# Routing of the first mixture layer in two groups, key splits moved behind it, and the second dense layer interleaved with the attention on both sides

## The diff under test

1. The routing of the first mixture layer is cut into `choose0` (expert choice and gate) and `rank0` (rank by a matmul, slot number), each run for batches 0 to 5 inside the end of the first attention, and for batches 6 and 7 after it. The six scatters of the first group also go into the attention.
2. The splits and stores of the second attention's keys are merged into the experts' stage (from 0.05 to 0.3 of it) instead of standing around the routing. The keys of the fourth attention are shifted from 0.05..0.9 to 0.15..0.95, with four empty steps in each unit.
3. The dense layer of the second layer loses its barrier, and so does the third attention. Its first gate and up blocks are merged into the end of the second attention, the rest into the front of the third one. Its hidden values and its silu values have other places in SBUF.
4. The first query split of each attention whose queries are split alone (the second) goes from POOL to DVE.

```diff
-KEYS1_FIRST = 4
+FFN1 = (11.35, 13.3, -0.95, 1.5, -0.9, 1.4)
+FIRST_GROUP = 6
+KEY_SPACE = 4
...
-            return [kp(0), kp(1), q, kt(0), kt(1), ks, store]
+            return [kp(0), kp(1), q] + [lambda: None] * KEY_SPACE + [kt(0), kt(1), ks, store]
...
     def attention(A, later, before):
-        if A.layer == 2:
-            barrier()
...
             if A.layer == 0 and u == 0:
+                at_group = FIRST_GROUP - 1 + at["end"]
+                streams += [([lambda: choose0(0)], at_group + 0.95, at_group + 0.95),
+                            ([lambda: rank0(0)], at_group + 1.3, at_group + 1.3),
+                            ([lambda b=b: add("scatter", b=b) for b in range(FIRST_GROUP)], at_group + 1.45, at_group + 1.6)]
...
     def moe_capacity():
         barrier()
         for e in (2, 3):
             eload(e, 0)
             eload(e, 1)
-        keys1_ahead(range(KEYS1_FIRST))
-        route(0, take("M"))
+        choose0(1)
+        rank0(1)
         v_last = values_ahead()
-        for b in range(NB):
+        for b in range(FIRST_GROUP, NB):
             add("scatter", b=b)
-        keys1_ahead(range(KEYS1_FIRST, NB))
         add("vscale", last_m=v_last)
...
+        keys1_steps = keys1_ahead()
         keys = keys_ahead()
-        merge((out, 0.0, 1.0), (values_turned(), 0.2, 0.5), (keys, 0.05, 0.9))
+        merge((out, 0.0, 1.0), (values_turned(), 0.2, 0.5), (keys1_steps, 0.05, 0.3), (keys, 0.15, 0.95))
...
+    def ffn1_first():
+        n = len(ffn_blocks(1)[0].widths)
+        return [(gate_up1(0, ch), FFN1[0] + (FFN1[1] - FFN1[0]) * ch / n) for ch in range(n)]
+
+    def ffn1_rest():
+        n = len(ffn_blocks(1)[0].widths)
+        return [(down1(tg, tc), FFN1[2 + tg] + 0.2 * tc) for tg in range(2) for tc in range(4)] \
+            + [(gate_up1(1, ch), FFN1[4] + (FFN1[5] - FFN1[4]) * ch / n) for ch in range(n)]
...
-        before = (moe_capacity, lambda: dense(1), sorted_pairs, sorted_experts)[i]()
+        before = (lambda: moe_capacity() + ffn1_first(), ffn1_rest, sorted_pairs, sorted_experts)[i]()
...
+                elif s.kind == "rank0":
+                    b0, b1 = s.k
+                    dst = m_begin(s.m)[:, 0:(b1 - b0) * 8]
+                    pe.wait_ge(chosen0, s.j + 1)
+                    pe.matmul(dst, lhsT=const("before"), rhs=oh0[:, b0:b1, :], start=True, stop=False)
+                    pe.matmul(dst, lhsT=const("ones"), rhs=rc0[:, b0:b1, :], start=False, stop=True
                               ).then_inc(bank_ready[s.m % BANKS], 1)
...
+                elif s.kind == "split" and s.kind_of == "q" and s.un.u == 0:
+                    link(dve.tensor_copy(high, xn[:, 0, :]))
+                    link(dve.tensor_tensor(tmp[:, 0:256], xn[:, 0, :], high, ALU.subtract))
+                    link(dve.tensor_copy(middle, tmp[:, 0:256]))
+                    dve.tensor_tensor(low, tmp[:, 0:256], middle, ALU.subtract).then_inc(parts_q, 1)
...
                 elif s.kind == "scatter":
-                    if s.b == 0:
-                        pool.wait_ge(routed, 1)
+                    if s.b in (0, FIRST_GROUP):
+                        pool.wait_ge(routed, 1 if s.b == 0 else 2)
                         pool.wait_ge(zero_in, 16 * 4)
```

More of the change, by code:

```diff
@@ L227, in keys_ahead, with keys1_ahead @@
         return out
-    def keys1_ahead(batches):
-        for u in batches:
+    def keys1_ahead():
+        out = []
+        for u in range(NB):
             keys1[u] = Record(A=ATT[1], u=u, k=take("k"))
-            add("split", un=keys1[u], A=ATT[1], kind_of="k1")
-            add("store", un=keys1[u], A=ATT[1], kind_of="k1")
+            out += [lambda u=u: add("split", un=keys1[u], A=ATT[1], kind_of="k1"),
+                    lambda u=u: add("store", un=keys1[u], A=ATT[1], kind_of="k1")]
+        return out
     def values_ahead():
@@ L501, in route, with group0, choose0, rank0 @@
         add("route", layer=layer, m=m, lm=last["lm"], exp_i=take("exp"))
+    def group0(g):
+        return (0, FIRST_GROUP) if g == 0 else (FIRST_GROUP, NB)
+    def choose0(g):
+        add("choose0", lm=last["lm"], exp_i=take("exp"), j=g, k=group0(g))
+    def rank0(g):
+        add("rank0", m=take("M"), j=g, k=group0(g))
     def moe_capacity():
@@ L648, in sorted_pairs, with gate_up1, f, down1 @@
             + [(gather(b), -0.005 if b < 6 else 0.1) for b in range(2, NB)]
+    def gate_up1(tg, ch):
+        blk = ffn_blocks(1)[0]
+        def f():
+            xt = [s for s in steps if s.kind == "xt" and s.xn.b == tg * 4 + 3][-1]
+            assert xt.layer == 1
+            last["T1", tg] = add("gu", layer=1, blk=blk, tg=tg, ch=ch, width=blk.widths[ch], h=tg, m=xt.m,
+                                 n=take("T"), sg=take("sg")).n
+        return f
+    def down1(tg, tc):
+        blk = ffn_blocks(1)[0]
+        def f():
+            s = add("down", layer=1, blk=blk, tg=tg, tc=tc, h=tg, last_T=last["T1", tg], n=take("S"))
+            stats(tg * 4 + tc, s.n)
+            item_free[blk.item] = s.n
+            if tg == 1 and tc == 3:
+                wload(9)
+                wload(10)
+        return f
+    def ffn1_first():
[5 more added lines that the diff above has]
+            + [(gate_up1(1, ch), FFN1[4] + (FFN1[5] - FFN1[4]) * ch / n) for ch in range(n)]
     def dense(layer):
-        if layer == 1:
-            barrier()
         blocks = ffn_blocks(layer)
@@ L657, in down @@
             blk, tg, h, last_T = work
-            final = blk is blocks[-1]
             for tc in range(4):
@@ L661, in down @@
                 s = add("down", layer=layer, blk=blk, tg=tg, tc=tc, h=h, last_T=last_T, x_after=x_after, n=take("S"))
-                if final and layer == 1:
-                    stats(tg * 4 + tc, list(s_count))
             h_free[h] = s.n
             s_last[0] = item_free[blk.item] = s.n
[L666 to L669, removed]
         xt_last = [s.m for s in steps if s.kind == "xt"][-1]
@@ L682, in dense @@
         down(pending)
-        return s_last[0] if layer == 2 else []
+        return s_last[0]
     before = []
@@ L741, in flamingo @@
         minus = arena[:, 16640:16768].bitcast(FP16)
-        Hb = arena[:, 0:8192].rearrange("p (r c n) -> p r c n", r=2, c=8)
         vf = arena[:, 0:2048].rearrange("p (m n) -> p m n", m=2)
@@ L818, in flamingo @@
                               for i in range(5)]
+        ra0, rc0, oh0 = [tmp2[:, 64 * i:64 * (i + 1)].rearrange("p (b e) -> p b e", b=NB) for i in range(3)]
         sg = Pt[:, 0:2, 0:512]
@@ L905, in flamingo @@
         route_pe = sem("route_pe")
-        routed = sem("routed")
+        chosen0, routed = sem("chosen0"), sem("routed")
         zero_in = sem("zero_in")
@@ L927, in flamingo, with hidden, silu_slot @@
         pool_chain = sem("pool_chain")
-        def hidden(layer):
-            return Hb if layer == 1 else Hb2
+        def hidden(layer, h, ch):
+            if layer == 1:
+                at = 6144 * h + 2048 * (ch // 2) + 1024 + 512 * (ch % 2)
+                return arena[:, at:at + 512]
+            return Hb2[:, h % 2, ch, :]
+        def silu_slot(layer, i):
+            return nb_t[:, i % 2, :] if layer == 1 else sg[:, i % 2, :]
         def uses2(i):
@@ L1419, in _ @@
                     dst = m_begin(s.m)
-                    pe.wait_ge(route_pe, 2)
+                    pe.wait_ge(route_pe, 1)
                     pe.matmul(dst[:, 0:128], lhsT=const("before"), rhs=cm[:, :, :], start=True, stop=False)
@@ L1454, in _ @@
                     dst = m_begin(s.m)
-                    pe.wait_ge(route_pe, 3)
+                    pe.wait_ge(route_pe, 2)
                     pe.matmul(dst[:, 0:32], lhsT=const("before"), rhs=oh[:, :, 0:4], start=True, stop=False)
@@ L1542, in _ @@
                     for ch, w in enumerate(s.blk.widths):
-                        ins = pe.matmul(psB[:, s.n % BANKS, 0:256], lhsT=hidden(s.layer)[0:w, s.h % 2, ch, s.tc * P:(s.tc + 1) * P],
+                        ins = pe.matmul(psB[:, s.n % BANKS, 0:256], lhsT=hidden(s.layer, s.h, ch)[0:w, s.tc * P:(s.tc + 1) * P],
                                         rhs=W[0:w, off + ch * 256:off + (ch + 1) * 256], start=(ch == 0), stop=(ch == last))
@@ L1644, in _ @@
                     act.activation(OnT[:, s.c, :], m_slot(s.m), ACT.Copy, scale=scale).then_inc(bank_used[s.m % BANKS], 1)
+                elif s.kind == "choose0":
+                    b0, b1 = s.k
+                    act.wait_ge(route_a, s.exp_i + 1)
+                    act.activation(ra0[:, b0:b1, :], ra0[:, b0:b1, :], ACT.Exp).then_inc(route_b, 1)
                 elif s.kind == "route":
                     act.wait_ge(route_a, s.exp_i + 1)
-                    n = {0: 8, 2: 16, 3: 4}[s.layer]
+                    n = {2: 16, 3: 4}[s.layer]
                     act.activation(ra[:, :, 0:n], ra[:, :, 0:n], ACT.Exp, scale=-1.0 if s.layer == 2 else 1.0
@@ L1703, in _ @@
                     sc = col("gs1", s.ch, w) if s.layer == 1 else 1.0
```

(74 more changed lines are left out.)

## The computation

```python
for i in range(4):
    x = x + tanh(g_xattn[i]) * xattn_i(layernorm(x), ctx)      # 16, 8, 16, 16 heads
    x = x + tanh(g_ffn[i])   * ffn_i(layernorm(x))

# ffn_0: 8 experts, top 1, each with room for 128 of the 1024 tokens
gates = softmax(x @ w_gate); idx1 = argmax(gates); mask1 = one_hot(idx1)
loc = cumsum(mask1, axis=0) - mask1            # rank of a token among its expert's, over ALL tokens in order
mask1 = mask1 * (loc < 128)
h = gelu(dispatched @ w1[e]);  out = h @ w2[e]  # 256 -> 1024 -> 256, combined with the gate

# ffn_1: dense, 256 -> 704 -> 256
hdn = silu((x @ gate_w.T) * gate_s) * ((x @ up_w.T) * up_s)
out = (hdn @ down_w.T) * down_s
```

## Where the time went without the edit

| | |
|---|---|
| median of 3 runs | 1230.61 us (1228.82 to 1235.83) |
| the profiled execution | 1231.18 us, span 1229.4 us |
| TensorE (PE) busy | 951.7 us, 77% |
| VectorE (DVE) busy | 655.6 us, 53% |
| ScalarE (ACT) busy | 438.9 us, 36% |
| GpSimd (POOL) busy | 386.6 us, 31% |
| mean granted TensorE clock | 0.875 |

### Profiler output for the unedited kernel

The page is one execution under the profiler, slowest core; times in us unless marked ns, Lnnn a source line. Parts: engine busy times, 40 slices in busy tenths (PEclk is TensorE's granted clock), DMA queues, the critical chain, the costliest instruction groups (busy, mean ns, idle before and its releaser), DMA issues.

```text
span 1229.4 us, 18893 instructions
## 1 busy us (share of the span) xinstructions
PE 951.7 (77%) x6616; PEld 563.7 (46%) x6616; DVE 655.6 (53%) x1548; ACT 438.9 (36%) x721; POOL 386.6 (31%) x519
## 2 busy tenths in 40 slices
PE   4899973588279899577557953899989998289993
PEld 1455542577234346455326731244444444146562
DVE  5778844143479424277652336978888862311111
ACT  1466651111036420354312410165656666022220
POOL 5223215312443001344122024156565656200002
PEclk9999996788679899799678975599999999589997
DMA  6344515363634000644144832101040001710002
GB/s 181 113 114 149 192 43 202 125 221 124 193 95 122 29 1 1 180 93 103 39 167 130 240 107 79 40 2 40 2 142 3 1 3 36 303 39 22 18 14 78
DMA packets 112700, 116.32 MB, mean 95 GB/s; under 512 B 58824, under 2 KB 102408, under 8 KB 109576
## 3 DMA queue, kind: packets, MB, share of 16 engines
q1 hardware_dynamic: 101760, 96.62, 25.6%
q10 hardware_dynamic: 7776, 10.10, 2.5%
q0 software_dynamic: 3072, 8.39, 2.2%
HBM read 88.17 MB, written 30.67 MB: 97 GB/s over the span
## 4 chain that ended last, share of the span: by engine, by line
PE 56%; DVE 17%; issue 9%; POOL 6%; DMA 5%; ACT 3%; SPq 2%; another core or an unknown queue 1%; POOLq 0%; DVEq 0%; ACTq 0%
PE psT L1179 7%; PE psT L1330 7%; PE psT L1478 6%; PE psB L1294 4%; DVE mxp L1871 4%; PE psO L1362 4%; PE psO L1374 3%; PE psB L1492 3%; DVE mxp L1875 3%; PE psB L1179 3%; PE psB L1300 3%; PE psB L1543 2%; PE psT L1441 2%; PE psB L1519 2%; PE psO L1364 2%
## 5 line engine op out<-in xcount | busy, mean ns | idle before, releaser
L1871 DVE TENSOR_REDUCE mxp<-psB 128x1 f32<-128x512 f32 x256 | 163.8, 684 | 37.3 <-PE psB L1294 36.6
L1330 PE MATMUL psT<-whole 99*128 99x256 bf16 (+2 forms) x1024 | 152.8, 275 | 19.1 <-issue 18.5
L1875 DVE TENSOR_REDUCE mxp<-psB 128x2 f32<-128x512 f32 x192 | 123.6, 685 | 30.1 <-PE psB L1300 29.7
L1630 ACT ACTIVATE Pt<-psT,ln 128x1024 f32<-128x1024 f32 x96 | 106.7, 1114 | 63.7 <-PE psT L1330 62.6
L1330 PEld LDWEIGHTS psT<-whole 99*128 99x128 bf16 (+2 forms) x1024 | 96.7, 101 | 62.2 <-issue 27.8
L1630 ACT ACTIVATE Pt<-psT 128x1024 f32<-128x1024 f32 x96 | 98.1, 1024 | 56.9 <-PE psT L1330 55.2
L2202 POOL TENSOR_TENSOR rstd<-vare,cst 128x1 f32<-128x1 f32 x64 | 35.7, 559 | 256.0 <-DVE vare L1789 255.7
L1294 PE MATMUL psB<-whole 96*128 96x512 bf16 x256 | 95.9, 426 | 24.6 <-DMA whole<-scr_q 14.3
L1300 PE MATMUL psB<-whole 96*128 96x256 bf16 x384 | 77.9, 305 | 35.6 <-DMA whole<-scr_q 22.3
L1478 PE MATMUL psT<-whole,qf 128*128 x176 | 82.2, 611 | 0.6 <-ACT qf L1680 0.6
L2259 POOL TENSOR_SCALAR nb_t<-Pt 128x1024 f16<-128x1024 f32 x64 | 67.4, 1052 | 39.1 <-ACT Pt L1630 37.0
(11 more groups left out here) (309 smaller groups left out, 1759.1 us busy)
## 6 DMA issues: line engine op xcount, KB each, us to landing
whole<-in_w SPq DMA_DIRECT2D x32, 512.0 KB, 4.7
whole<-in_w SPq DMA_DIRECT2D x5, 3072.0 KB, 10.3
xn<-scr_sorted ACTq DMA_DIRECT2D x42, 128.0 KB, 2.2
scr_q<-sq SPq DMA_DIRECT2D x48, 96.0 KB
whole<-scr_q SPq DMA_DIRECT2D x24, 192.0 KB
whole<-scr_k SPq DMA_DIRECT2D x24, 192.0 KB, 3.5
scr_sorted_out<-xn SPq DMA_DIRECT2D x31, 128.0 KB, 2.6
scr_k<-sk SPq DMA_DIRECT2D x32, 96.0 KB, 1.9
```

The lines of the kernel that those rows point to most:

```text
L1330: ins = pe.matmul(psT[:, s.n % 2, i * A.T:(i + 1) * A.T], lhsT=k_at[:, h * kw + s.c * P:h * kw + (s.c + 1) * P], rhs=q_at[:, h * A.T:(h + ...
L1630: act.activation(p_slot(A, s.p)[:, 0:4 * A.T], psT[:, s.n % 2, 0:4 * A.T], ACT.Exp, bias=bias, scale=scale).then_inc(T_used[s.n % 2], 1)
L1871: dve.tensor_reduce(mxp[:, s.un.g % 2, at:at + 1], psB[:, s.n % BANKS, :], AX.X, ALU.max).then_inc(bank_used[s.n % BANKS], 1)
L1875: dve.tensor_reduce(mxp[:, s.un.g % 2, at:at + 2], psB[:, s.n % BANKS, :].rearrange("p (h n) -> p h n", h=2), AX.X, ALU.max).then_inc(bank ...
```

## Timing with the edit

The kernel now needs 3.6% less time.

The changed kernel takes 1186.93 us (median of 4 runs, 1184.78 to 1187.33) against 1230.62 us; the ratio of the runs is 0.9635, 95% interval 0.9603 to 0.9666, which is 44.9 us (41 to 49) off; the medians alone differ by 43.7 us. From here on, gains are worked out from the ratios, since each group of runs has its own runs of the kernel before beside it. Its profiled execution took 1187.16 us with a span of 1185.4 us.

A forecast was written before the change was run, and what follows sets the result against it. The prediction took the two changed stretches, routing and dense layer, as bound by latency, not an engine's work. Its sum was 1230.6 - 25 - 1 - 21 + 3 = 1187; it said 1189 us, range 1172 to 1208.

The forecast's parts named there:

- That key splits and their stores held the scatters: Routing: slot numbers out at 194.1 us, scatters only from 201.7, as POOL waits for a key store and splits two more.
- 3 us charged for the first group inside the attention: First attention's end: six scatters on POOL and about 25 small DVE instructions were charged as 3 us lost.
- The experts' start near 203 us: Start of the experts after the new routing order: near 203 us, 23 us earlier than the 226.6 us before.
- two scatters and 4.5 us of landing and reload: Between slot numbers and experts: two scatters about 1.3 us apart, then some 4.5 us until tokens are landed and reloaded.
- 2 to 3 us from a clock that has not dropped: Experts' stage: runs at a clock that has not dropped, worth 2 to 3 us more.
- Key splits beside the experts at no cost: Experts' stage: the moved key splits fit beside the experts, where POOL is mostly idle; no cost was charged.
- 4 us won at the end of the second attention: Dense layer's overlap: 4 us of idle time to be won at the end of the second attention.
- 17 at the front of the third: Third attention's front: some 13 us of idle time, plus about 4 us that its half-clock end costs, to be won.
- 3 us given back for two weight loads of 3 and 0.8 MB among the third attention's repacks, and for in-order waits: Third attention: loads 9 and 10 falling among its repacks, together with in-order waits, were expected to cost 3 us.
- 1 us for the query split on DVE: Query split moved to DVE: forecast to gain 1 us.
- 26 were forecast: Routing and experts: 23 us from the earlier start and 2 to 3 us from the clock; together entered as -25 us.
- 21 - 3 = 18: Stretch with the dense layer: 21 us gained from idle time and clock, 3 us given back for loads and in-order waits.

## Review

### Why the prediction came out right, and where it missed

The main cause of the measured 44.9 us is that idle time of TensorE was taken out at two places that do not touch each other. With the routing's part alone the kernel took 1207.9 us (22.3 us off by its ratio), with the dense layer's overlap alone 1206.2 us (22.9 us off), and the product of the two ratios is that of the whole change. In the two traces TensorE's idle time fell by 37.4 us, and its busy time by 6.6 us more at a mean clock of 0.889 instead of 0.875. Within the routing's part the cause is one of the two edits, moving the splits and stores of the second attention's keys behind the routing. With the key splits put back around the routing, and the routing still in two groups, the kernel took 1212.4 us, 27.4 us more by the ratios; with the routing in one group and the splits left beside the experts it took 1188.6 us, the same as the changed kernel within the intervals, which leave about 6 us.

- **That key splits and their stores held the scatters: right.** Before, the slot numbers were out at 193.9 us and the scatters began at 201.7; POOL had stood 9.5 us for a key store that took 9.86 us to land behind eight weight loads, where later ones landed in 2.2 us. Four more splits and stores then kept the queue that reloads the tokens busy until 224.1 us. The lines of the kernel before, first of its timeline, then the store in its chain of waits:

```profile
196.49 0.41 POOL L2183 TENSOR_SCALAR sk<-whole 128x256 bf16<-128x256 f32 x1 [9.54 <-DMA scr_k_high<-sk]
...
224.09 1.10 SPq L1145 DMA_DIRECT2D qf<-scr_sorted  x2
```
```profile
186.48 9.86 DMA scr_k_high<-sk
```

  The Trainium skill, "DMA: Bandwidth & Descriptors", section "Issuing engines are not separate DMA queues", says that transfers of all issuing engines run and interleave on the same 16 DMA engines. The slow store behind the weight loads is in keeping with that but does not test it, as here both came from the same queue.
- **3 us charged for the first group inside the attention: mis-sized.** The last batch's rstd came 9.1 us later (190.5 us instead of 181.4). With the first group taken out of the attention it came at 182.7 us, so 7.8 us are the group's; the other 1.3 us were there one batch earlier. Of the 7.8 us, 4.8 are the last batch's update of x (185.94 us with the group, 181.19 without), behind DVE's expert choice, ranks and slot numbers, which stand among the attention's own normalisations in one instruction stream. The rest is POOL finishing six scatters (variance ready at 187.4 us, rstd 3.1 us later). What came back was a shorter routing chain, which the forecast did not count: from rstd to slot numbers 8.5 us instead of 12.7. With all eight batches in one group it was 10.1 us, so 1.6 us are the grouping's. The other 2.5 us have nothing to do with it: 1.9 came with the routing's steps of the changed kernel, which are not only cut into groups but also in another order (a sum prepared while the rank matmul runs, the gate multiplied after the slot numbers), as the chain took 10.8 us with one group and the key splits around it; and 0.7 more with these splits gone from POOL beside it. The slot numbers were therefore 4.9 us late, not 3.
- **The experts' start near 203 us: missed by 4.2 us, it was 207.2.** 1.9 us are the later slot numbers. From them to the first expert matmul it took 8.2 us, where two scatters and 4.5 us of landing and reload, 7.1 us, were forecast. And the forecast's own terms, 194.1 + 3 + 2.6 + 4.5, add up to 204.2, not 203.
- **2 to 3 us from a clock that has not dropped: right in kind, the experts' stage gained 4.0 us** (91.5 to 87.6 us). Its 464 matmuls were busy for 4.7 us less, at a mean clock of 0.96 instead of 0.89. The Trainium skill, "TensorE: Matmul & The Clock Gate", section "What's actually happening", has the array throttled by default and released by activity. The traces agree: after 26.2 us of idle the first 32 matmuls took 6.38 us, after 1.9 us of idle 3.82 us.
- **Key splits beside the experts at no cost: too kind.** They bring a new wait of 5.9 us of TensorE. With the routing in one group and the splits beside the experts, the stage ran at the clock of the kernel before, 0.89, and was 93.5 us long instead of 91.5, so in that pair of traces they cost about 2 us.
- **Dense layer, 4 us won at the end of the second attention and 17 at the front of the third: borne out.** With only the gate and up blocks of the first group overlapped, the kernel took 1201.0 us; by the ratios the end of the second attention is worth 6.6 us (its interval reaches zero) and the front of the third 16.0 (known to about 8 us). The traces have 4.1 and 16.5 us.
- **3 us given back for two weight loads of 3 and 0.8 MB among the third attention's repacks, and for in-order waits: the loads are not it.** Issued about six batches later they changed the ratio by nothing (0.9635 both ways, known to about 6 us), and in the traces the lead over the kernel with the early loads grew by only 0.2 us across the place where they had been (0.40 us ahead before it, 0.56 behind it). The wait of 3.4 us in the third attention that I would have blamed on them stayed at 2.5. What the in-order waits cost was not measured by itself.
- **1 us for the query split on DVE: not isolated.** From the first combination of the experts' outputs to the first maximum took 15.0 us before and 14.4 after.

The forecast of 1189 us (its terms give 1186.6, and the rest has no reason given) met the measured 1186.9 partly because misses cancelled. In the two traces the routing and the experts gave 23.4 us where 26 were forecast: 19.4 instead of 23 up to the experts' start, 4.0 instead of 2 to 3 in their stage. The stretch with the dense layer gave 19.3 us where 21 - 3 = 18 were, and 1.3 us came from the layers behind, where nothing was forecast. The grouping, the change's first item, was forecast to gain by leaving two scatters behind the slot numbers instead of eight; what it saved there its delay of the last batch used up, so that the experts started at 207.2 us with it and at 207.5 without. What it may be worth through the warmer clock of the experts' stage stays open.

### What to carry to other kernels

Before splitting a serial step into an early and a late part, look for what else stands in the same in-order queues: here moving two kinds of unrelated work (splits on POOL, stores on SyncE's queue) behind the step gave 20 to 27 us, and splitting the step gave nothing that the times show, since its early part delayed the very batch that the late part waits for. A latency-bound front of a pipeline is the place for a neighbour's dense matmuls: some 46 us of matmuls (22 of gate and up, 24 of down steps) laid over a front with 13 us of idle took that idle out and gave 16 us, with the granted clock at 1.00 where it had been 0.64 and 0.50. And a transfer that overlaps a wait in the trace need not be its cause; move it and see whether the wait goes.

### What the runs showed of the hardware

The idle before a stage showed in the clock of its start. After 8.5 us of TensorE idle (routing in one group) the experts' first ten microseconds ran at 0.66, after 1.9 us (two groups) at 1.00, with the first expert matmul at the same time within 0.4 us. In one pair of profiled executions the stage then took 93.5 against 87.6 us; over all runs the difference was 1.5 us, with about 6 us to either side.

A 128 KB store of keys took 9.86 us to land behind eight 512 KB weight loads and 2.2 us without them; it cost time because POOL, and with it the scatters, stood behind it.
